# Reordered products in a four-stage transformer kernel: value products of attention, pooled products and transposes of coattention

## What was changed

In attention the loop over four equal rounds becomes one written list. The value products stand behind the score products 4, 7, 13 and 16 of a step (counted from 1), where they stood behind 4, 8, 12 and 16; the eight units of `first_scores` stand behind scores 2, 3, 4 (behind the value products), 8 (two), 11 and 14 (two). What a group of value products computes is unchanged: behind score 4 still the last group of the step before.

In coattention `pooled` moves from behind the last feature to behind the third one, and the computation of `wx` on VectorE, with the normalisation of the next batch ahead of it, moves before the last context; `wx` becomes double buffered. The transposes of the next batch move into the current one, in two halves: the first before the last feature, the second behind the last context transposes and a wait until the last feature's PSUM tile is read. The copies of the transposes on VectorE are split likewise.

```diff
--- before.py
+++ after.py
@@ -693,22 +693,44 @@
             maxima(0)
             for n in range(UNITS + 2, LEAD):
                 first_scores(n)
+            def ahead(s, i):
+                n = UNITS * s + LEAD + i
+                if n < UNITS * STEPS:
+                    first_scores(n)
+
             for s in range(STEPS):
                 pe.wait_ge(lowered, s + 1)
-                for kt in range(QT):
-                    ahead = UNITS * s + LEAD + 2 * kt
-                    scores(s, kt, 0)
-                    scores(s, kt, 1)
-                    if ahead < UNITS * STEPS:
-                        first_scores(ahead)
-                    if kt == 2 and s + 1 < STEPS:
-                        maxima(s + 1)
-                    scores(s, kt, 2)
-                    if ahead + 1 < UNITS * STEPS:
-                        first_scores(ahead + 1)
-                    scores(s, kt, 3)
-                    if s + kt:
-                        values(*divmod(s * QT + kt - 1, QT))
+                scores(s, 0, 0)
+                scores(s, 0, 1)
+                ahead(s, 0)
+                scores(s, 0, 2)
+                ahead(s, 1)
+                scores(s, 0, 3)
+                if s:
+                    values(s - 1, 3)
+                ahead(s, 2)
+                scores(s, 1, 0)
+                scores(s, 1, 1)
+                scores(s, 1, 2)
+                values(s, 0)
+                scores(s, 1, 3)
+                ahead(s, 3)
+                ahead(s, 4)
+                scores(s, 2, 0)
+                scores(s, 2, 1)
+                if s + 1 < STEPS:
+                    maxima(s + 1)
+                scores(s, 2, 2)
+                ahead(s, 5)
+                scores(s, 2, 3)
+                scores(s, 3, 0)
+                values(s, 1)
+                scores(s, 3, 1)
+                ahead(s, 6)
+                ahead(s, 7)
+                scores(s, 3, 2)
+                scores(s, 3, 3)
+                values(s, 2)
             values(STEPS - 1, QT - 1)
 
         @block.vector
@@ -1520,7 +1542,7 @@
         hqT = sb("hqT", [P, 2, DC, S], F32)
         ehT = sb("ehT", [P, 2, DC, S], F32)
         hq = sb("hq", [P, 2, D], F32)
-        wx = sb("wx", [P, DC, D], F32)
+        wx = sb("wx", [P, 2, DC, D], F32)
         yb = sb("ybC", [P, 2, D], F32)
         nmax = sb("nmax", [P, QT], F32)
         lsum = sb("lsum", [P, QT], F32)
@@ -1567,15 +1589,14 @@
 
         @block.tensor
         def _(pe):
-            def transposes(b, v):
-
-                for i in range(2):
-                    pe.wait_ge(e_ready, b * QT + 2 * i + 2)
-                    for q in range(2):
-                        for c in range(DC):
-                            last = pe.transpose(ps_T[i][:, c, q * P:(q + 1) * P],
-                                                e[:, v, 2 * i + q, c * P:(c + 1) * P], id32)
-                    last.then_inc(eT_done, 1)
+            def transposes(b, v, i):
+
+                pe.wait_ge(e_ready, b * QT + 2 * i + 2)
+                for q in range(2):
+                    for c in range(DC):
+                        last = pe.transpose(ps_T[i][:, c, q * P:(q + 1) * P],
+                                            e[:, v, 2 * i + q, c * P:(c + 1) * P], id32)
+                last.then_inc(eT_done, 1)
 
             def similarity(b, q):
                 n = b * QT + q
@@ -1632,7 +1653,7 @@
                 pe.wait_ge(eh_ready, n + 1)
                 wait(pe, out_used, n - 1)
                 cols = slice(q * P, (q + 1) * P)
-                terms = [(eT[:, v, c, cols], wx[:, c, :]) for c in range(DC)]
+                terms = [(eT[:, v, c, cols], wx[:, v, c, :]) for c in range(DC)]
                 terms += [(hqT[:, v, c, cols], wqv[:, 1, c, :]) for c in range(DC)]
                 terms += [(ehT[:, v, c, cols], wqv[:, 2, c, :]) for c in range(DC)]
                 for i, (l, r) in enumerate(terms):
@@ -1642,7 +1663,6 @@
             def batch(b, v, before, last):
 
                 feature = lambda q: features(b - 1, 1 - v, q) if before else None
-                transposes(b, v)
                 if before:
                     pe.wait_ge(eT_ready, 2 * b + 1)
                 feature(0)
@@ -1659,11 +1679,17 @@
                 context(b, 2)
                 context_transposes(b, 1)
                 feature(2)
+                pooled(b, v)
                 context(b, 3)
                 context_transposes(b, 2)
+                if not last:
+                    transposes(b + 1, 1 - v, 0)
                 feature(3)
-                pooled(b, v)
                 context_transposes(b, 3)
+                if not last:
+                    if before:
+                        pe.wait_ge(out_used, b * QT)
+                    transposes(b + 1, 1 - v, 1)
 
             pe.wait_ge(w_in, 16 * 4)
             pe.wait_ge(ctx_in, 16 * 3)
@@ -1674,6 +1700,8 @@
                 pe.matmul(ps_h[:, 4:7], ones[:, :], wabs[:, 0, :], start=True, stop=False)
                 pe.matmul(ps_h[:, 4:7], ones[:, :], wabs[:, 1, :], start=False, stop=True).then_inc(wsum_done, 1)
                 pe.wait_ge(wstat_step, 1)
+            for i in range(2):
+                transposes(0, 0, i)
             batches(pe, batch, weight_sums)
             for q in range(QT):
                 features(B - 1, (B - 1) % 2, q)
@@ -1688,10 +1716,11 @@
                                       less_mean[:, ds(n, 1)], rstd[:, ds(n, 1)], ALU.add, ALU.mult)\
                        .then_inc(e_ready, 1)
 
-            def transposed(b, v):
-                for i in range(2):
-                    dve.wait_ge(eT_done, b * 2 + i + 1)
-                    dve.tensor_copy(eT[:, v, :, i * 2 * P:(i + 1) * 2 * P], ps_T[i][:, :, :]).then_inc(eT_ready, 1)
+            def transposed(b, v, i):
+                dve.wait_ge(eT_done, b * 2 + i + 1)
+                dve.tensor_copy(eT[:, v, :, i * 2 * P:(i + 1) * 2 * P], ps_T[i][:, :, :]).then_inc(eT_ready, 1)
+
+            def similar_rows(b, v):
                 dve.wait_ge(eT_ready, 2 * b + 2)
                 for c in range(DC):
                     last = dve.tensor_scalar(sT[:, c, :], eT[:, v, c, :], wsim[:, 1, c:c + 1],
@@ -1735,7 +1764,7 @@
                 dve.wait_ge(qT_done, b * QT + q + 1)
                 dve.tensor_copy(hqT[:, v, :, q * P:(q + 1) * P], ps_qT[:, :, :]).then_inc(qT_ready, 1)
 
-            def pooled_weights(b):
+            def pooled_weights(b, v):
 
                 dve.wait_ge(hc_done, b + 1)
                 dve.reciprocal(rz[:, :], ps_h[:, 2:3]).then_inc(hc_step, 1)
@@ -1743,7 +1772,7 @@
                 dve.tensor_scalar(hc[:, :], ps_h[:, 0:2], rz[:, 0:1], None, ALU.mult).then_inc(hc_step, 1)
                 dve.wait_ge(hc_step, b * 2 + 2)
                 for c in range(DC):
-                    last = dve.scalar_tensor_tensor(out=wx[:, c, :], in0=wqv[:, 3, c, :], scalar=hc[:, c:c + 1],
+                    last = dve.scalar_tensor_tensor(out=wx[:, v, c, :], in0=wqv[:, 3, c, :], scalar=hc[:, c:c + 1],
                                                     in1=wqv[:, 0, c, :], op0=ALU.mult, op1=ALU.add)
                 last.then_inc(wx_ready, 1)
 
@@ -1761,7 +1790,8 @@
 
             def batch(b, v, before, last):
                 updated = lambda q: residual(b - 1, q) if before else None
-                transposed(b, v)
+                transposed(b, v, 1)
+                similar_rows(b, v)
                 own_part(b, v)
                 maximum(b, 0)
                 updated(0)
@@ -1777,17 +1807,21 @@
                 context(b, 2)
                 context_transposed(b, v, 1)
                 updated(2)
+                if not last:
+                    normalise(b + 1, 1 - v)
+                pooled_weights(b, v)
                 context(b, 3)
                 context_transposed(b, v, 2)
+                if not last:
+                    transposed(b + 1, 1 - v, 0)
                 updated(3)
-                if not last:
-                    normalise(b + 1, 1 - v)
-                pooled_weights(b)
                 context_transposed(b, v, 3)
             dve.wait_ge(norm["steps"], 5)
             normalise(0, 0)
             dve.wait_ge(w_in, 16 * 4)
             dve.wait_ge(ctx_in, 16 * 3)
+            transposed(0, 0, 0)
+
             def weight_means():
                 dve.wait_ge(wsum_done, 1)
                 dve.tensor_scalar(wstat[:, 0:3], ps_h[:, 4:7], 1.0 / (D * INNER), 1e-5, ALU.mult, ALU.max)\
```

## What the kernel has to compute

```
def _L0_xattn_ref(target, context, ...):        # 16 heads of 16
    attn = jnp.einsum('bhld,bhkd->bhlk', q, k) * scale
    attn = jax.nn.softmax(where(mask, attn, -inf), axis=-1)
    x = jnp.einsum('bhlk,bhkd->bhld', attn, v)
...
def _L1_xattn_ref(encoder_hc, decoder_hq, w_sim, b_sim, W_qv, b_qv):   # encoder = layernorm(x), decoder = context
    Sim = (encoder_hc @ w1)[:, :, None] + (decoder_hq @ w2)[:, None, :] + einsum('bid,bjd->bij', encoder_hc * w3, decoder_hq) + b_sim[0]
    A = softmax(Sim, axis=2)
    hq_hat = einsum('bij,bjd->bid', A, decoder_hq)
    Batt = softmax(max(Sim, axis=2), axis=1)
    hc_bar = einsum('bi,bid->bd', Batt, encoder_hc)[:, None, :]
    feats = concatenate([encoder_hc, hq_hat, encoder_hc * hq_hat, encoder_hc * hc_bar], axis=-1)
    return feats @ W_qv + b_qv
...
x = x + tanh(g_xattn[0]) * _L0_xattn_ref(layernorm(x), ctx, ...)
x = x + tanh(g_ffn[0]) * _L0_ffn_ref(layernorm(x), ...)      # mixture of experts
x = x + tanh(g_xattn[1]) * _L1_xattn_ref(layernorm(x), ctx, ...)
x = x + tanh(g_ffn[1]) * _L1_ffn_ref(layernorm(x), ...)      # quantised linear layers
```

## Where the time went without the edit

| what | value |
|---|---|
| median of 3 runs | 730.57 us (729.45 to 732.29) |
| the profiled execution | 729.56 us, span 727.3 us |
| attention with value products | from 84.0 to 260 us of the span |
| coattention, steady part | about 500 to 640 us |
| TensorE busy, 150 to 210 us | 59.03 of 60 us |
| ScalarE, VectorE busy, 150 to 210 us | 49.60, 51.16 of 60 us |
| TensorE busy, 530 to 550 and 550 to 570 us | 19.68 and 18.46 of 20 us |
| granted TensorE clock there | 0.88 and 0.91 |
| row maximum on VectorE (L722) | 128 of 1220 ns on average |
| exponentials on ScalarE (L825) | 134.6 us busy, 34.2 us idle before them |

### One profiled run, no edit

How to read it: one execution, slowest core, us unless ns; L and a number is a source line. 1 busy time by engine, 2 the same in 40 slices (tenths; PEclk the granted TensorE clock), 3 DMA queues, 4 the chain that set the end, 5 groups by cost and what they waited for, 6 DMA issues and landing times. The chain is left out here.

```text
span 727.3 us, 9826 instructions
## 1 busy us (share of the span) xinstructions
PE 658.4 (91%) x3348; PEld 414.3 (57%) x3348; DVE 458.0 (63%) x778; ACT 340.6 (47%) x598; POOL 311.2 (43%) x482
## 2 busy tenths in 40 slices
PE   4997899999999878989999999997899999986885
PEld 2663434343434247656777878774668576853553
DVE  4877888888888237497343433435374655469894
ACT  2554588888888863544222223422311212013564
POOL 9757657586444407500010100101131717256796
PEclk9997599999999999999999999998989999988999
DMA  8469945636300058003000000001000000000001
GB/s 270 149 240 268 199 44 85 90 52 88 47 1 1 1 194 327 16 0 125 5 1 1 0 0 0 1 0 59 1 0 1 0 1 0 1 0 9 30 29 50
DMA packets 23143, 43.40 MB, mean 60 GB/s; under 512 B 4060, under 2 KB 10848, under 8 KB 22336
## 3 DMA queue, kind: packets, MB, share of 16 engines
q1 hardware_dynamic: 15224, 31.02, 12.7%
q0 software_dynamic: 6048, 10.03, 10.3%
q10 hardware_dynamic: 1832, 1.84, 1.2%
HBM read 32.27 MB, written 10.49 MB: 59 GB/s over the span
## 5 line engine op out<-in xcount | busy, mean ns | idle before, releaser
L722 DVE TENSOR_REDUCE mx<-ps_f 128x2 f32<-128x1024 f32 x128 | 151.4, 1220 | 27.5 <-PE ps_f L660 27.2
L825 ACT ACTIVATE prob<-ps_s 128x512 f32<-128x512 f32 x256 | 134.6, 608 | 34.2 <-PE ps_s L678 34.1
L678 PE MATMUL ps_s<-q_stacks,k_stacks 53*128 53x512 f32 x256 | 90.1, 484 | 5.7 <-ACT prob L825 3.3
L678 PEld LDWEIGHTS ps_s<-q_stacks,k_stacks 53*128 53x128 f32 x256 | 35.8, 188 | 86.9 <-ACT prob L825 70.8
L660 PE MATMUL ps_f<-k_stacks,q_stacks 53*128 53x512 f32 x256 | 64.4, 454 | 6.8 <-DVE mx L722 4.7
L687 PE MATMUL ps_o<-prob,vst 128*32 128x512 f32 x512 | 69.0, 612 | 0.0
L1310 DVE SCALAR_TENSOR_TENSOR h<-ps_u,most,qs 128x512 f32<-128x512 f32 x32 | 24.0, 750 | 62.7 <-ACT qs L1240 62.7
L180 POOL TENSOR_TENSOR norm_tmp_att<-st 128x4 f32<-128x4 f32 x4 | 1.0, 240 | 145.4 <-DVE st L1349 145.4
L1240 ACT ACTIVATE qs<-ps_g 128x512 f32<-128x512 f32 x40 | 23.9, 597 | 82.5 <-PE ps_u L1111 82.5
L749 POOL TENSOR_TENSOR q_stacks<-minus,q_stacks 128x1024 fp32r<-128x1024 f32 x16 | 38.0, 2373 | 37.8 <-ACT minus L816 35.9
L1817 ACT ACTIVATE qs<-ps_SC,nmax 128x512 f32<-128x512 f32 x16 | 11.0, 688 | 68.0 <-DVE nmax L1703 68.0
(11 more groups left out here) (305 smaller groups left out, 1478.4 us busy)
## 6 DMA issues: line engine op xcount, KB each, us to landing
k_stacks<-room_k POOLq DMA_DIRECT2D x18, 256.0 KB, 5.7
q_stacks<-room_q POOLq DMA_DIRECT2D x18, 256.0 KB, 5.3
up<-in_up SPq DMA_DIRECT2D x10, 256.0 KB, 6.4
x<-in_x SPq DMA_DIRECT2D x4, 512.0 KB, 10.6
ctx_raw<-in_ctxTC SPq DMA_DIRECT2D x4, 512.0 KB, 6.6
room_k<-k_high SPq DMA_DIRECT2D x4, 512.0 KB, 4.6
room_k<-k_low SPq DMA_DIRECT2D x4, 512.0 KB, 6.4
room_q<-q_high SPq DMA_DIRECT2D x4, 512.0 KB, 5.8
```

The source lines that it names most:

```text
L678: pe.matmul(ps_s[n % 3][:, :], ks[rows(h), 2 * s + pair, kt * P:(kt + 1) * P], qs[rows(h), 2 * s + pair, :], start=True, stop=True).then_i ...
L722: dve.tensor_reduce(mx[:, f % 2, qt, 2 * pair:2 * pair + 2], ps_f[n % 2][:, :, :], AX_X, ALU.max).then_inc(used, 1)
L825: act.activation(prob[:, kt % 2, j, :], ps_s[n % 3][:, :], ACT.Exp, scale=SCALE)\
```

## Measured

The edit saved 1.4% of the run time.

The changed kernel takes 719.44 us (median of 4 runs, 717.3 to 727.23), the kernel before 730.01 us beside it. The ratio is 0.9864, with a 95% interval of 0.9822 to 0.9906: faster by 1.4%, 10.6 us. The profiled execution took 717.3 us, with a span of 715.0 us.

The account below looks back on a forecast made before the run. TensorE and ScalarE were taken to hold each other in attention, and TensorE to bound a coattention batch. About 5 us plus 4.2 + 3.4 + 1 - 1.4, about 7, made some 12 us: 730.6 to 718.5 us, range 711 to 727.

Parts of the forecast that it names:

- 5 us from attention: Attention: 0.35 us saved a step, from a shrunken ScalarE gap and before the paired units, about 5 us over some 15 steps.
- 7 us from coattention: Coattention: 4.2 us of waits, 3.4 of slow features and 1 at the first boundary, less 1.4 for a new wait.
- in attention, ScalarE is starved behind three value groups of four, and the copy of the sums can cover a second one: Attention step: ScalarE idles 0.60 us behind three value groups; covering the second with the sums' copy shrinks one gap to 0.15.
- coattention's waits at the edges go, 4.2 us, and the new wait costs 1.4: Batch edges: TensorE's waits for transposes' copies (3.0 us) and wx (1.2) go; waiting for the last feature's residual costs 0.7 twice.
- the features behind an edge run slowly because of the wait, and a filled edge gives 1.7 us twice: Behind coattention's edge wait, four feature products take 2.08 and 1.65 us instead of 1.03; filling it gives 1.7 us, twice.
- the first batch's edge gives perhaps 1 us, having no features: Coattention's first boundary, taken to be without features, may give 1 us.

## Afterwards

### Why the prediction had the right time but not the right parts

The prediction was 718.5 us (711 to 727), and 719.44 us were measured. Its two terms, 5 us from attention and 7 us from coattention, fared differently.

**Main cause of the outcome.** The time fell because coattention, from its first similarity product to the end of its last feature product, got 7.2 us shorter (143.4 to 136.2 us). With the coattention part alone the kernel took 720.7 us, ratio 0.988 (0.9824 to 0.9937); with the attention order alone it took 730.97 us, ratio 1.0003 (0.9969 to 1.0037). Inside coattention the gain is chiefly that TensorE no longer runs at its lower clock behind the edges of the batches. Before, ten groups of four feature products behind the four edges (batch 0 to 1, 1 to 2, 2 to 3, and the end of the last batch) took 17.6 us in total where 10.3 us is their full rate (ten times 1.03), 7.3 us too much; after, the slowest such group takes 1.10 us. The granted clock over 500 to 640 us rose from 0.91 to 0.99 (1.00 is 2.4 GHz, 0.50 is 1.2 GHz). TensorE's named waits in coattention did not shrink: 12.2 us before, 13.7 after.

**Step: in attention, ScalarE is starved behind three value groups of four, and the copy of the sums can cover a second one.** The traces fit this mechanism. A full step, four heads of one batch, fell from 11.18 to 10.90 us, 0.28 us where 0.35 was said, and two gaps of 0.6 us are left of three. It was not tested apart: with the second value group alone moved back behind score 8 a step took 11.87 us and ScalarE idled 1.06 us there, but that edit also took away the score between the group and the two units behind it. The term of 5 us over 15 steps was too large: in the profiles the fifteen steps took 166.0 us instead of 169.4, and of these 3.4 us the last step's end and the projection behind it gave back 2.5. The traces show two reasons. Two steps out of 15 take 11.42 us: the earlier value group now needs sooner the values that GpSimd stages behind a memset of 3.52 us. In the changed kernel's timeline (start us, us):

```profile
155.02 3.52 POOL L588 MEMSET q_stacks<- 128x4096 f32 x1
...
158.48 0.42 POOL L776 COPY vst<-va 128x272 f32<-128x272 f32 x1
...
159.01 1.06 PE L687 MATMUL ps_o<-prob,vst 128*32 128x512 f32 x8 [0.46 <-ACT prob L847]
...
160.53 1.65 ACT L847 ACTIVATE prob<-ps_s 128x512 f32<-128x512 f32 x3 [0.54 <-PE ps_s L678]
```

The wait of 0.46 us is put down to ScalarE, but the copy of the values ended at 158.90 us, and the products begin right behind it; in the profile of the changed kernel with less GpSimd work in coattention the same wait, 0.45 us, is put down to that copy. Second, at the end of attention TensorE fell to 1.2 GHz: in the changed kernel between 250 and 261 us, so that attention's end took 17.75 us instead of 16.13 and the projection 0.9 us more; with the attention order alone some 3 us behind that end, so that the projection took 2 us more. Where the clock held, in that kernel with less GpSimd work in coattention, attention and projection together took 218.5 us against 222.0 before, 3.5 us less; where it fell they took 221.2 to 224.9 us (in two of these four profiles the second step was slow as well, 12.1 and 11.9 us). It fell in four of five profiles with the new order and in neither of two with the old one; it also fell with the second value group moved back behind score 8. In line with this the mean granted clock of whole executions was 0.945 to 0.957 (median 0.949) in ten with the attention order alone and 0.950 to 0.962 (median 0.957) in thirteen of the kernel before beside them. This suggests that the order makes the clock fall, but what in the order does it was not isolated: TensorE's busy time just ahead, 3.19 and 3.86 us in two windows of 4 us, adds up to no less than the 3.46 and 3.33 us of before.

**Step: coattention's waits at the edges go, 4.2 us, and the new wait costs 1.4.** These waits went, but as a sum the term was wrong: all waits of TensorE in coattention grew from 12.2 to 13.7 us. The second half of the transposes waits for the last feature's residual (0.8 us twice, forecast as 0.7), and TensorE now waits for similarities' inputs (3.5 us in two, 1.9 in one before) and for `hqT`, the transposed contexts (1.8 us). The longest wait for `hqT`, 1.04 us, comes from GpSimd, which the prediction left out. Its list from the last product for `ehT` of one batch, through statistics, normalisation and three passes over a weight matrix, to the all-reduce of the next batch takes 20.7 us (559.2 to 579.9 us), and the way from the all-reduce back to that product through TensorE 13.0 us (579.9 to 592.9). The two make up 33.7 us, the time from one batch to the next, as any such loop does; that it is tight shows in the waits at its joints: VectorE stood 2.52 us for the all-reduce and TensorE 1.04 us for VectorE's copy behind it. With two of the three passes left out for the second and third matrix the batch took 31.9 us and coattention 133.2 us, so the passes hold back 3.0 us of possible gain. Not all of that need be the loop's: the same passes also slowed VectorE beside them, whose update of the residual took 1.66 us instead of 0.48. A gap of 5.85 us in front of the all-reduce is part of the 20.7 us. The Trainium skill, "GPSIMD Engine Reference", section 2.1 on dispatch, says that the first call of a freshly loaded GpSimd kernel pays a load of about 6 us that no instruction in a profile shows; the 5.85 us of idle time without a named releaser agree with that, though no run here takes the cause apart.

**Step: the features behind an edge run slowly because of the wait, and a filled edge gives 1.7 us twice.** The size was right for the two edges that it counted (1.7 and 1.6 us), but the first edge and the end of the last batch, which it left out, had 2.3 and 1.8 us, 7.3 us in all; and the cause was not the wait alone. Before the change the pooled products, eighteen products of a single column in 2.1 us, stood directly in front of transposes and the wait of 1.52 us:

```profile
560.96 1.93 PE L1623 MATMUL ps_h<-ez,ks 128*128 128x1 f32 x16
...
563.12 1.30 PE L1576 MATMUL ps_TC<-c,ks 128*128 128x128 f32 x8
```

With the pooled products back at the edge and only the transposes moved, the wait was halved (0.76 us) and the features still took 2.05 and 1.63 us; coattention was 140.5 us. With the pooled products moved and the transposes left at the edge, TensorE waited 2.2 us there and the features took 1.13 and 1.03 us; coattention was 138.1 us. So at the two middle edges the clock fell behind the pooled products where transposes and a wait followed them; transposes and a wait without them did not bring it down, and neither did the same products in front of full context products in the changed kernel. The moved pooled products alone are worth 5.3 us and the halved transposes alone 2.9 us; together 7.2 us. But, counted from one batch's similarities to the next, the 5.3 us came from the first batch (2.6 us) and the last (2.4 us, where a wait of 1.15 us for `wx` went with the slow features); at the two edges between, where TensorE's wait grew from 1.5 to 2.2 us, 0.5 us and nothing were left of the faster features. The 2.9 us came from the first batch alone. At the first edge, with the sums of the weights behind it, the features were slow in either of these two kernels, and only both moves together brought them to 1.10 and 1.03 us.

**Step: the first batch's edge gives perhaps 1 us, having no features.** Wrong on both counts: the edge from batch 0 to batch 1 has the features of batch 0, and it gave the most: from the first similarity of a batch to that of the next the time fell by 3.3 us there, against 1.7 and 0.5 us at the next two and 1.7 us in the last batch.

**The sum.** 10.6 us were measured where 12 were forecast. The right total is in part luck: attention's 5 us came to nothing that can be measured, and coattention's 7.2 us is what its terms added up to, although by these sums it was the clock that brought it and not the waits. The remaining 3.4 us lie outside coattention; in the profiles most of them are in stretches that the change leaves alone (-2.9 and -1.4 us), of which the first alone varied by 3.4 us between profiles.

### What to carry to other kernels

Before counting waits at a stage's edge, read the durations of the instructions behind it: here the lower clock behind the edges cost 7.3 us and the waits there 4.2. Moving the tiny products in among full ones kept the clock up even where the wait grew, at the two middle edges, but by itself it saved only 0.5 us and nothing there; with the transposes moved as well it was 1.7 and 0.5 us. When one engine's list is reordered, follow what it now needs earlier (staged values behind a long memset, an all-reduce behind a neighbour's side work): here GpSimd's side work held back up to 3.0 us beside the 7.2 that were gained. And judge a step that got shorter inside a loop by the whole stretch with what follows it: 0.28 us a step were plain in the trace and gone in the time.

### What the runs showed of the hardware

TensorE's clock fell behind single-column products, which count as busy, where transposes and a wait followed them: before, the window from 550 to 570 us, with eighteen of them and a wait of 1.52 us, showed TensorE busy for 18.46 of 20 us at a granted clock of 0.91. In the changed kernel, with the same products in front of full context products, the granted clock from 550 to 558 us was 1.00.

VectorE and GpSimd got in each other's way where GpSimd's passes of 128x2048 met VectorE's products for the similarities. The two that take 1.00 us at 559.81 us took 3.73 us at 524.93, in the changed kernel's timeline:

```profile
524.39 1.97 POOL L1873 TENSOR_SCALAR qs<-qs,wstat 128x2048 f32<-128x2048 f32 x1
...
524.93 3.73 DVE L1726 TENSOR_SCALAR ks<-ks,wsim 128x512 f32<-128x512 f32 x2
```

```profile
559.81 1.00 DVE L1726 TENSOR_SCALAR ks<-ks,wsim 128x512 f32<-128x512 f32 x2
```

TensorE waited 1.57 us for them, so part of the first edge's gain was lost there. (Before the change they took 4.15 us at that edge, while TensorE was busy with its slow features.) The Trainium skill, "SBUF — State Buffer", section "Who interferes with whom", says that such an instruction of VectorE can need the pair of ports it shares with GpSimd, and that whoever comes second is blocked until the first is through; the 3.73 us against 1.00 agree with it.
